# Spreading a layer norm's reciprocal deviations: scaled diagonals against a ones matrix in place of broadcast stationary sides

### What is the reference?

```python
def layer_norm(x, w, b):
    mu = x.mean(-1, keepdims=True)
    var = ((x - mu) ** 2).mean(-1, keepdims=True)
    return (x - mu) * jax.lax.rsqrt(var + EPS) * w + b

h = conv1d(x, embed_w, embed_b)                        # 7 taps
h = layer_norm(h.transpose(0, 2, 1), norm_w, norm_b).transpose(0, 2, 1)
for each of 8 layers:                                  # a scan
    y = layer_norm(conv1d(h, dw, db, groups=DIM).transpose(0, 2, 1), lw, lb)
    y = gelu(y @ W1.T + B1) @ W2.T + B2
    h = h + (g * y).transpose(0, 2, 1)
h = layer_norm(h.transpose(0, 2, 1), final_ln_w, final_ln_b)
h = h + linear_attention(_layernorm(h))
h = h + experts(_layernorm(h))                         # 8 heads, the best 8 of 128 x 128 experts each
```

### What does the change do?

ScalarE gets a new step after the root and the two shifts of each layer norm: four copies of the identity matrix, each scaled by one column of reciprocal deviations, written into the buffer of the squares. TensorE then multiplies a constant matrix of ones with these diagonals, 256 columns at a time, where it had four matmuls of 128 columns with a broadcast column as stationary side and the identity as moving side. The values that reach the PSUM banks are the same.

```diff
+        rstd_diag = square
...
+        diag_made = sem("diag_made")
...
             def spread_std(m, k):
 
-                pe.wait_ge(inverted, at(16, m * LNS + (k + 1)))
-                for i in range(TILES):
-                    col = i % (TILES // 2) * P
-                    last = mm(spread_bank[i // (TILES // 2)][:, col:col + P], rstd[:, i:i + 1].broadcast_to([P, P]),
-                              ident[:, :], start=True, stop=True)
-                    if i % (TILES // 2):
-                        last.then_inc(spread, 1)
+                for i, p in enumerate(PARTS):
+                    pe.wait_ge(diag_made, at(16, m * 2 * LNS + (2 * k + i + 1)))
+                    mm(spread_bank[i][:, 0:SEQ // 2], ones[:, :], rstd_diag[:, p], start=True, stop=True)\
+                        .then_inc(spread, 1)
...
+            def diagonals(m, k):
+
+                act_e.wait_ge(inverted, at(67, m * LNS + (k + 1)))
+                for i in range(TILES):
+                    last = activate(rstd_diag[:, i * P:(i + 1) * P], ident[:, :], ACT.Copy, scale=rstd[:, i:i + 1])
+                    if i % 2:
+                        last.then_inc(diag_made, 1)
+
             def stats(m, k):
                 nc.scalar.preload_act_table(ACT.Sqrt)
                 squares(m, k)
                 roots(m, k)
+                diagonals(m, k)
...
                 if k is not None:
                     roots(m, k)
+                    diagonals(m, k)
                 dense_begun(q, plan, c)
```

### Where does the old version spend its time?

How to read it: one execution, slowest core, us unless ns; L and a number is a source line. 1 busy time by engine, 2 the same in 40 slices (tenths; PEclk the granted TensorE clock), 3 DMA queues, 4 the chain that set the end, 5 groups by cost and what they waited for, 6 DMA issues and landing times.

```text
span 9864.7 us, 145574 instructions
## 1 busy us (share of the span) xinstructions
PE 7934.2 (80%) x31102; PEld 5703.4 (58%) x31102; DVE 7566.4 (77%) x40087; ACT 4991.6 (51%) x9601; POOL 7137.6 (72%) x7318
## 2 busy tenths in 40 slices
PE   8788868888788788887888878888779888778752
PEld 6556546656566565664666655666556665456530
DVE  3678877888777887788877888778877788777775
ACT  3445445555455455554555545555445555445431
POOL 0777777677776777777776767777777677777777
PEclk7889879889888898888998988998889898888875
DMA  1334445545554445544555444554455544554543
GB/s 31 106 106 130 134 137 152 138 131 148 151 149 136 133 143 156 144 134 135 146 156 139 137 138 143 155 144 137 138 147 154 135 140 140 144 137 132 139 136 100
DMA packets 982822, 1338.76 MB, mean 136 GB/s; under 512 B 598929, under 2 KB 730386, under 8 KB 967186
## 3 DMA queue, kind: packets, MB, share of 16 engines
q0 software_dynamic: 350208, 956.77, 34.6%
q1 hardware_dynamic: 631698, 372.24, 13.5%
HBM read 1202.62 MB, written 125.83 MB: 135 GB/s over the span
## 4 chain that ended last, share of the span: by engine, by line
PE 30%; POOL 25%; DVE 17%; issue 11%; ACT 4%; DMA 1%; DVEq 0%; POOLq 0%; ACTq 0%; SPq 0%
POOL ring L471 25%; PE bank_a L543 4%; DVE ring L1362 4%; PE bank_c L543 3%; PE bank_u L664 3%; PE bank_c L575 2%; PE bank_s L630 2%; PE bank_d L703 2%; PE bank_d L685 2%; PE bank_a L584 2%; PE bank_d L693 2%; PE bank_b L584 2%; PE bank_a L575 1%; PE bank_b L555 1%; DVE acc L1390 1%
## 5 line engine op out<-in xcount | busy, mean ns | idle before, releaser
L471 POOL DMA_INDIRECT ring<-in_experts,expert x7296 | 7135.1, 978 | 2710.6 <-issue 2395.8
L1362 DVE CUSTOM_DVE_ANT_0 ring<-ring,tok 128x128 f32<-128x128 f32 x7296 | 1615.7, 287 | 365.0 <-DMA ring<-in_experts,expert 344.7
L664 PE MATMUL bank_u<-ring,ident 128*128 128x512 f32 x1824 | 1103.9, 697 | 201.7 <-ACT ring L930 141.7
L930 ACT ACTIVATE ring<-ring,val 128x128 f32<-128x128 f32 x3648 | 1147.6, 390 | 88.6 <-DVE val L1381 88.6
L920 ACT ACTIVATE tanh<-tanh_in 128x16 f32<-128x16 f32 x456 | 98.3, 216 | 2115.2 <-DVE tanh_in L1370 2115.2
L1390 DVE SCALAR_TENSOR_TENSOR acc<-ring,val,acc 128x128 f32<-128x128 f32 x3192 | 904.0, 346 | 18.5 <-DVE val L1381 5.5
L543 PE MATMUL bank_a<-h,dw 128*128 128x256 f32 x3584 | 887.4, 401 | 0.0
L685 PE MATMUL bank_d<-dense_q,down 128*128 128x256 f32 x1792 | 592.6, 462 | 334.0 <-DVE dense_acc L1319 248.4
L703 PE MATMUL bank_d<-hot_a,hot_b 128*128 128x256 f32 x1792 | 600.9, 468 | 313.8 <-DVE hot_b L1295 244.6
L543 PE MATMUL bank_c<-h,dw 128*128 128x256 f32 x3584 | 816.0, 379 | 0.0
L543 PEld LDWEIGHTS bank_a<-h,dw 128*128 128x128 f32 x3584 | 691.6, 199 | 158.5 <-issue 65.7
(11 more groups left out here) (205 smaller groups left out, 14891.5 us busy)
## 6 DMA issues: line engine op xcount, KB each, us to landing
ring<-in_experts,expert POOLq DMA_INDIRECT x7296
masks_d<-staged SPq DMA_DIRECT2D x112, 1024.0 KB, 4.7
mask<-masks_d SPq DMA_DIRECT2D x224, 512.0 KB
down<-in_down_t SPq DMA_DIRECT2D x448, 128.0 KB
up<-in_up_b SPq DMA_DIRECT2D x448, 128.0 KB
out<-outt SPq DMA_DIRECT2D x114, 64.0 KB
xin<-in_x SPq DMA_DIRECT2D x32, 200.0 KB
w<-in_w SPq DMA_DIRECT2D x2, 1536.0 KB
```

The costliest lines, as they stand in the source:

```text
L471: pool.indirect_dma_start(ring[:, slot % RING, k, :], None, t["experts"], bass.IndirectOffsetOnAxis(ap=expert[:, g % 2, col:col + 1], axis=0),
L664: mm(bank_u[:, :].rearrange("p (k d) -> p k d", d=DIM), ident[:, :], ring[:, slot % RING, ON_DVE:TOPK, DIM:2 * DIM], start=(head == 0), st ...
L930: last = activate(up_row, up_row, ACT.Copy, scale=val[:, pair % 2, col:col + 1])
L1362: s = step(v.tensor_tensor_reduce(ring[:, r, k, 0:DIM], ring[:, r, k, 0:DIM], tok[:, g % 2, 0:DIM], 1.0, 0.0, ALU.mult, ALU.add, d[:, col: ...
```

### What were the times without the change?

| what | value |
|---|---|
| median of 3 runs | 9878.04 us |
| profiled execution, its own time | 9866.41 us |
| profiled execution, span | 9864.7 us |
| PE busy | 7934.2 us (80%) |
| DVE busy | 7566.4 us (77%) |
| POOL busy | 7137.6 us (72%) |
| ACT busy | 4991.6 us (51%) |
| chain that ended last | PE 30%, POOL 25%, DVE 17%, issue 11%, ACT 4% |

### Did it help?

The edit cost 2.7% of the run time.

The changed kernel takes 10142.82 us (median of 4 runs, 10135.0 to 10149.83), the kernel before 9877.46 us beside it. The ratio is 1.0269, with a 95% interval of 1.0251 to 1.0287: 265 us slower.

The account below looks back on a forecast made before the run. Two chains nearly in balance were taken as the bound: GpSimd's gathers, and the compute of TensorE, ScalarE and VectorE. 1.0 us for each of 372 layer norms gives 370 us; about half, 185 us, reaches the end: 10060 us, range 9940 to 10180.

Parts of the forecast that it names:

- ScalarE's lateness: Behind the diagonals on ScalarE, dense activation, scaled rows, table load and GELUs move by about 1.27 us; little hides it.
- When the diagonals are ready: Root starts at 5016.18; first half of diagonals at about 5017.8, second at 5018.4; spread ends near 5018.9, formerly 5018.0.
- What TensorE saves: At the spread, four 256-column passes replace eight of 128: 0.04 us for each of 384 layer norms, 15 us at most.
- What hides the two delays: VectorE's four accumulations hide part of the spread's delay; little hides the 1.27 us delay of ScalarE's later work.
- How much reaches the end: About half the compute chain's delay, 185 us; GpSimd and its issue hold 36% of the chain, where delay is largely absorbed.
- 370 us: Delay on the compute chain: 1.0 us for each of the 372 layer norms inside the cycles.
- The feared way to the other side: TensorE mostly reaches the spread late, diagonals already there, the ring hiding ScalarE's delay; only 15 us saved left, 9863 us.

### Why was the prediction right, and where its steps failed?

The forecast was slower, 10060 us with a range of 9940 to 10180; measured were 10142.82 us. Direction and range held; the forecast loss of 182 us was short of the measured 265 us. That the total stayed in the range is in part luck: the prediction took ScalarE's lateness for dearer than it is, and TensorE's passes and the share that reaches the end for cheaper, and these errors partly cancel.

- **Main cause: the spread's wait for ScalarE.** TensorE's weight loads waited 207.4 us at the spread before and 639.5 us after. With all diagonals made and nobody waiting for them at the spread the kernel took 9980.92 us against 9865.24, 116 us slower: ScalarE's 1.27 us alone make under half of the loss, and about 150 us, over half, come with the wait and the new form of the spread. With a wait for VectorE's accumulations put ahead of the spread in the kernel before, and not one diagonal made, it took 10199.97 us against 9864.07, 336 us slower: a wait alone can cost the whole loss. That wait was longer than the change's (the loads idle 706.6 us, VectorE's multiplies waiting 431.3 us for the spread where they wait 326.6 us with the change), so the price of the change's own wait alone isn't measured.
- **When the diagonals are ready: right.** From the two shifts and a price of 1.27 us for four copies the prediction had the first half 1.6 us after the root and the spread's end 0.9 us later than before. The trace has four diagonals in 1.27 us, the spread starting 1.62 us after the root (median of 384) and ending 1.04 us later than before on average.
- **What TensorE saves: wrong in sign.** The prediction allowed 15 us at most, from passes at full clock: 0.86 us for four wide ones against 0.90 us for eight narrow ones. The instructions did halve, 3072 to 1536, but their busy time went from 529.5 to 613.7 us. At a granted clock of 1.00 throughout, a spread took 1.28 us where it had taken 1.05: its second half waits for the second two diagonals, and it starts behind a gap (with the wait alone and unchanged instructions 1.16 us). At 0.50 throughout, 1.2 GHz of 2.4, it took 2.07 us in both kernels. And fewer spreads ran wholly at 1.00, 202 of 384 where it had been 240.
- **What hides the two delays: half right.** The prediction said that VectorE's accumulations hide part of the spread's delay. They do: VectorE's first multiply starts 0.40 us later on average where the spread ends 1.04 us later, and with the spread waiting only for the two shifts the kernel lost 24 us. They don't hide all: that multiply waited 240.5 us where it had waited 36.8 us, and TensorE itself stood still. The prediction also said that little hides ScalarE's lateness behind the diagonals (dense activation, GELUs). That failed: alone this lateness cost 116 us, 0.3 us for each layer norm, of the 1.27 us by which ScalarE is late.
- **How much reaches the end: too low.** The prediction let half of 370 us through, since GpSimd's gathers held a third of the chain. The 265 us are 72% of 370, a sum that no run measures by itself. GpSimd's wait for a buffer grew from 285.4 to 545.8 us, and its share of the chain fell from 25% to 7%: with the compute chain slower the gathers bounded little.
- **The feared way to the other side** was that TensorE arrives late at the spread and finds the diagonals made. It seldom does: with the change it waited there 377 times for 384 layer norms.

What isn't settled is how the wait's cost divides between TensorE's standstill, the lower clock that it ran at, and the late multiply; in every run they came together. Nor is the split of the loss between the wait and ScalarE's lateness fixed: with the diagonals made ahead of the shifts the first loads of the spread waited 154 us less, but the ratio was 1.0271 against 1.0269, as the multiply then waited for the shifts, and the waits for the dense activation and the GELUs grew by 190 us.

### What carries over to other kernels?

Before work is moved off a busy engine, ask what its queue will wait for in its place: TensorE's spread had half the instructions here and kept it busy 84 us longer, and a producer two engines away set when it could go on. The price of matmuls read from a gapless stretch at full clock (0.86 us for four passes) was not the price here: 1.28 us at that clock, with a producer feeding the second half, and 2.07 us at the lower one. To price such a change, run the work without the wait (here 116 of 265 us) and the wait without the work, and compare how long the consumers wait in each: the wait put in here was longer than the change's, and cost 336 us.

### What did the runs show of the hardware?

TensorE spent more of its time at the lower of its two clocks, but no run shows that the new wait brought the clock down. In the first layer norm the granted clock fell from 1.00 to 0.50 at 21.1 us in both kernels: with the change TensorE had idled 1.66 us until then, in the kernel before it had idled 0.57 us and then worked for a microsecond. The later spread met the lower clock, and took 2.07 us for 1.15. In both kernels the clock rose again between 31 and 32 us (0.83 and 0.85 in that microsecond, 1.00 from there), after TensorE had worked without a gap from 22.6 us in the one and 21.1 us in the other. The Trainium skill ("TensorE: Matmul & The Clock Gate", Part 1) says that the throttled state is the default and that activity releases it; the trace agrees in that rise. Over the whole run TensorE's busy time at 0.50 grew from 1882 to 2130 us, and at 1.00 it shrank from 6052 to 5967 us. The mean granted clock was 0.854 to 0.859 with the change, 0.832 to 0.834 with the diagonals made behind the activation of the dense piece, and 0.861 to 0.867 in the kernel before.

ScalarE held back work that was ready: with the diagonals made for nobody, the GELUs behind them kept TensorE waiting 152.3 us instead of 14.4. The same page of the Trainium skill ("Architectural detail") calls ScalarE's queue strictly first in, first out, and the trace agrees: in all 384 layer norms the four copies stand right behind the second shift, and the table load and the GELUs come after them.
